# A hybrid transformer layer on eight cores: a new order of the steps in four engine queues, with ones products added

### Which function is being tuned?

```python
def reference(...):          # x is (1, 1024, 256)
    x = x + attn_a(layernorm(x))      # ternary weights, decayed causal heads
    x = x + ffn(layernorm(x))         # 8 experts, the top 2 mixed
    x = x + attn_b(layernorm(x))      # features of q and k, causal, chunks of 64
    x = x + ffn(layernorm(x))
    return x

def ffn(x):
    p, idx = top_k(softmax(x @ router_w + router_b), 2)
    gates = einsum('bsk,bske->bse', p / sum(p), one_hot(idx, 8))
    expert_out = gelu(einsum('bsh,ehd->ebsd', x, expert_w) + expert_b)
    return einsum('bse,ebsd->bsd', gates, expert_out) @ out_w + out_b

def attn_b(x):
    q = (q @ fq1_w.T + fq1_b) * (q @ fq2_w.T + fq2_b)       # k likewise
    o = inter + intra                                       # linear attention, 16 heads of 16
    o = o * rsqrt(mean(o * o, -1) + 1e-5) * norm_w          # per head: a square root
    return o @ wo.T
```

### Which lines change?

All four queues become plain lists in another order, without the loops over `s`. TensorE gets `fill` (6, 4 and 16 ones products in the set-up), `keep_array` (twice 4, between the last tiles) and 18 instead of 9 products in the third `warm_up`. The values of the last tile go to `EX` instead of `KB` and wait for a GELU that has read `EX`, not for the features. On ScalarE a `gelu_table` stands between the GELUs of the first tile and `root_table` behind those of the third; none stands around `roots_b` any more. In the tail `tanh(8)` comes behind the first GELU. Helpers that are not shown are as they were.

```diff
@@ -286,6 +286,10 @@
 
             return u if u <= OWN_U else u + 1
 
+        def values_of(u):
+
+            return KB[:, 0:D] if u < NT - 1 else EX[:, 0, 0:D]
+
         block = ctx.enter_context(nc.Block())
...
@@ -673,7 +659,7 @@
 
                 since(act, k_G, u if u < OWN_U else u - 1)
                 n = ORDER[u]
-                act.activation(v_own if u == OWN_U else v_b, KB[:, 0:D], ACT.Copy,
+                act.activation(v_own if u == OWN_U else v_b, values_of(u), ACT.Copy,
                                scale=c[:, C_VALID + n:C_VALID + n + 1]).then_inc(b_vcopy, 1)
 
...
+            gelu_table()
+            gelu(0, 3)
+            hi_x(1)
...
+            gelu(2, 3)
+            root_table()
+            tanh(3)
+            hi_a(2)
+            gelu(3, 0)
...
             copy_values(7)
-            root_table()
             squares_b()
             roots_b()
-            gelu_table()
-            hi_z(LAST)
-            hi_x(LAST)
-            tanh(LAST)
-            gelu(LAST, 0)
-            gelu(LAST, 1)
-            gelu(LAST, 2)
-            gelu(LAST, 3)
-            hi_a(LAST)
+            hi_z(8)
+            hi_x(8)
+            gelu(8, 0)
+            tanh(8)
+            gelu(8, 1)
+            gelu(8, 2)
+            gelu(8, 3)
+            hi_a(8)
 
         @block.tensor
...
@@ -792,6 +827,14 @@
                 pe.wait_ge(s_ones, 1)
                 for _ in range(n):
                     pe.matmul(S[:, 0:P], ones[:], ones[:], start=True, stop=True)
+
+            def fill(n):
+                for _ in range(n):
+                    pe.matmul(TF[:, D:D + P], ones[:], ones[:], start=True, stop=True)
+
+            def keep_array(n):
+                for _ in range(n):
+                    pe.matmul(GB[:, D:D + P], ones[:], ones[:], start=False, stop=False, skip_group_check=True)
 
             def keep_clock(n):
...
@@ -1042,9 +1085,12 @@
                 project_b(KB[:, D:2 * D], W_K2).then_inc(k_proj, 1)
 
             def values_b(u):
-
-                pe.wait_ge(k_f, pair_of(u) + 1)
-                project_b(KB[:, 0:D], W_V).then_inc(b_v, 1)
+                if u == NT - 1:
+
+                    pe.wait_ge(f_gelu, GROUPS * (NT - 1) + 3)
+                else:
+                    pe.wait_ge(k_f, pair_of(u) + 1)
+                project_b(values_of(u), W_V).then_inc(b_v, 1)
 
             def own_queries():
...
@@ -1079,109 +1125,213 @@
                                      skip_group_check=True)
                 last.then_inc(b_inter, 1)
 
+            sum_magnitudes(0)
             warm_up(4)
-            sum_magnitudes(0)
             warm_up(6)
+            sum_magnitudes(1)
             turn_h(0)
-            warm_up(9)
+            warm_up(18)
             turn_h(1)
             project(0)
+            fill(6)
             turn_h(2)
-            sum_magnitudes(1)
             project(1)
+            state_products(0)
             turn_qk(0)
-            state_products(0)
+            turn_h(3)
             project(2)
+            state_products(1)
             turn_qk(1)
-            state_products(1)
-            state_products(2)
+            fill(4)
             turn_qk(2)
             fold(0)
+            state_products(2)
             scores(0, 0)
-            turn_h(3)
             fold(1)
             scores(0, 1)
-            for s in range(NT + 2):
...
+            fill(16)
+            heads(0)
+            project(3)
+            sums(0)
+            project_out(0)
+            turn_qk(3)
+            state_products(3)
+            scores(1, 0)
+            turn_h(4)
+            project(4)
+            scores(1, 1)
+            turn_x(0)
...
+            values_b(4)
+            keep_array(4)
+            turn_b(5)
+            router(7)
+            experts(7, 0)
+            turn_a(6)
+            project_k(5)
+            mix_out(6)
+            values_b(5)
+            experts(7, 1)
+            own_queries()
+            experts(7, 2)
+            own_turns()
+            experts(7, 3)
+            turn_b(6)
+            project_k(6)
+            turn_a(7)
+            scores(8, 0)
+            state_b(4)
+            mix_out(7)
+            values_b(6)
+            heads_own(0)
             state_b(6)
             turn_b(7)
-            heads_own(0)
+            scores(8, 1)
             project_k(7)
+            values_b(7)
+            keep_array(4)
+            state_b(7)
             heads_own(1)
-            values_b(7)
-            state_b(7)
+            inter_b()
             keep_clock(3)
-            inter_b()
             keep_clock(8)
             turn_z()
-            project_out(LAST)
+            project_out(8)
             keep_clock(9)
-            turn_x(LAST)
+            turn_x(8)
             router(8)
-            experts(LAST, 0)
-            experts(LAST, 1)
-            experts(LAST, 2)
-            experts(LAST, 3)
+            experts(8, 0)
+            experts(8, 1)
+            experts(8, 2)
+            experts(8, 3)
             keep_clock(5)
-            turn_a(LAST)
             keep_clock(2)
-            mix_out(LAST)
+            turn_a(8)
+            mix_out(8)
             keep_clock(1)
...
@@ -1492,142 +1642,243 @@
             pad_values()
             magnitudes(0)
             magnitudes(1)
-            statistics(0)
+            mean_magnitude(0)
             negative_decays()
-            mean_magnitude(0)
-            centred(0)
             scaled_weights(0)
+            clipped_weights(0)
             scaled_weights(1)
             magnitudes(2)
+            statistics(0)
+            centred(0)
             variances(0, 1)
-            clipped_weights(0)
+            mean_magnitude(1)
+            scaled_weights(2)
             clipped_weights(1)
-            scaled_weights(2)
+            clipped_weights(2)
+            statistics(1)
+            statistics(2)
             ternary(0)
-            clipped_weights(2)
+            centred(1)
+            scaled_weights(3)
             lo_h(0)
             ternary(1)
-            statistics(1)
-            centred(1)
-            statistics(2)
             ternary(2)
             statistics(3)
             centred(2)
+            clipped_weights(3)
+            variances(1, 4)
+            statistics(4)
+            centred(3)
             lo_h(1)
-            variances(1, 4)
-            centred(3)
+            causal_decay()
+            add_state(0)
             lo_h(2)
-            mean_magnitude(1)
+            statistics(5)
+            expert_differences(0)
             sum_weights()
-            add_state(0)
-            statistics(4)
-            statistics(5)
+            add_state(1)
+            centred(4)
+            centred(5)
             statistics(6)
-            scaled_weights(3)
+            add_state(2)
+            folded_lo(0)
             statistics(7)
-            expert_differences(0)
-            add_state(1)
+            mask(0, 0)
+            lo_h(3)
+            expert_lo(0)
             expert_differences(1)
-            causal_decay()
-            add_state(2)
             router_differences()
-            folded_lo(0)
-            expert_lo(0)
-            mask(0, 0)
-            variances(4, NT)
             output_norm()
+            mask(0, 1)
+            variances(4, 8)
+            ternary(3)
+            expert_differences(2)
+            lo_z(0)
+            expert_differences(3)
+            norm_sums(0)
+            residual_a(0)
+            add_state(3)
+            stats_x(0)
+            lo_h(4)
+            mask(1, 0)
+            norm_x(0)
+            centred(6)
+            mask(1, 1)
+            add_state(4)
+            expert_lo(1)
             mixture_lo()
-            expert_differences(2)
-            mask(0, 1)
-            centred(4)
-            for s in range(NT + 2):
```

More of the change, by code:

```diff
@@ L433, in _ @@
             decayed_k(2)
-            expert_differences(0)
             own_heads(1)
-            expert_differences(1)
+            causal_decay()
+            own_heads(2)
+            expert_lo(0)
+            roots(4, 8, 2)
+            expert_lo(1)
+            decayed_k(3)
+            norms(0)
+            unit_channel()
+            expert_differences(1)
+            root_x(0)
+            decayed_q(1)
+            own_heads(3)
+            biased_x(0)
+            decayed_k(4)
             expert_differences(2)
-            causal_decay()
@@ L484, in _ @@
+            decayed_q(2)
+            norms(1)
+            expert_lo(3)
+            root_x(1)
+            biased_x(1)
+            decayed_k(6)
+            own_heads(5)
+            norms(2)
+            decayed_q(3)
+            biased_x(2)
+            root_x(2)
+            decayed_q(4)
             root_b(0)
-            root_x(2)
-            biased_x(2)
             norms(3)
             keys(0)
+            own_heads(6)
+            root_b(1)
             decayed_q(5)
-            root_b(1)
+            biased_x(3)
@@ L497, in _ @@
```

(457 more changed lines are left out.)

138 lines of the change are left out of this document (15 added, 123 removed).

### What does the profiler show before the change?

How to read it: one execution, slowest core, us unless ns; L and a number is a source line. 1 busy time by engine, 2 the same in 40 slices (tenths; PEclk the granted TensorE clock), 3 DMA queues, 4 the chain that set the end, 5 groups by cost and what they waited for, 6 DMA issues and landing times.

```text
span 225.6 us, 4307 instructions; the slowest of 8 cores (218.4 to 225.6 us)
## 1 busy us (share of the span) xinstructions
PE 194.0 (86%) x1530; PEld 168.2 (75%) x1530; DVE 162.6 (72%) x437; ACT 83.6 (37%) x204; POOL 61.0 (27%) x89
## 2 busy tenths in 40 slices
PE   4658478398989899999999999999969899988793
PEld 4648467296867788698896988988949679987583
DVE  4685969966777858998889979978787776104562
ACT  2485806143963741333413313314231241033140
POOL 1013797625028204205304042050040302100200
PEclk9999959669999999999999999999988999557999
DMA  5899920000000000000000000000000000000000
GB/s 150 266 312 301 299 88 1 0 3 0 3 1 0 3 0 1 3 0 3 0 4 1 0 3 0 3 0 3 1 0 0 0 3 0 3 0 0 0 1 23
DMA packets 3956, 8.36 MB, mean 37 GB/s; under 512 B 480, under 2 KB 1760, under 8 KB 3680
## 3 DMA queue, kind: packets, MB, share of 16 engines
q1 hardware_dynamic: 3936, 8.10, 11.7%
HBM read 7.96 MB, written 0.13 MB: 36 GB/s over the span
## 4 chain that ended last, share of the span: by engine, by line
issue 34%; PE 33%; POOL 9%; DVE 7%; DMA 7%; SPq 6%; ACT 3%; POOLq 0%; DVEq 0%
PE EX L991 9%; DMA wk_n<-in_wk 7%; PE KB L1030 6%; SPq L302 2%; PE TA L923 2%; PE S L888 2%; PE S L799 2%; PE TA L910 2%; PE TF L1009 2%; PE EX L823 2%; POOL wproj_f L377 2%; PE GB L1071 1%; DVE pr L1265 1%; POOL r2m L365 1%; SPq L304 1%
## 5 line engine op out<-in xcount | busy, mean ns | idle before, releaser
L1367 DVE SCALAR_TENSOR_TENSOR wout_f<-hb,gates,wout_f 128x256 f32<-128x256 f32 x63 | 32.2, 511 | 4.8 <-ACT hb L634 2.6
L991 PE MATMUL EX<-we_hi,x_hi 128*128 128x512 f32 x72 | 30.6, 425 | 1.6 <-ACT x_hi L622 1.1
L634 ACT ACTIVATE hb<-EX 128x512 f32<-128x512 f32 x36 | 21.4, 596 | 28.3 <-PE EX L991 28.3
L991 PE MATMUL EX<-we_lo,x_hi 128*128 128x512 f32 x72 | 28.9, 402 | 0.0
L991 PE MATMUL EX<-we_hi,x_lo 128*128 128x512 f32 x72 | 28.9, 402 | 0.0
L365 POOL TENSOR_TENSOR r2m<-u,mhalf 128x1 f32<-128x1 f32 x8 | 4.4, 550 | 67.5 <-DVE u L1272 67.5
L1265 DVE TENSOR_TENSOR pr<-S,decay 128x1024 f32<-128x1024 f32 x16 | 19.5, 1219 | 1.8 <-PE S L888 1.8
L888 PE MATMUL S<-qT,kT 32*128 32x128 f32 x256 | 19.4, 292 | 0.2 <-DVE pr L1265 0.2
L888 PEld LDWEIGHTS S<-qT,kT 32*128 32x128 f32 x256 | 16.4, 195 | 2.2 <-issue 0.8
L991 PEld LDWEIGHTS EX<-we_hi,x_hi 128*128 128x128 f32 x72 | 13.7, 190 | 5.2 <-issue 1.7
L1030 PE MATMUL KB<-wb_hi,h_hi 128*128 128x256 f32 x52 | 16.7, 321 | 0.7 <-ACT we_f L676 0.6
(11 more groups left out here) (228 smaller groups left out, 481.7 us busy)
## 6 DMA issues: line engine op xcount, KB each, us to landing
we_f<-in_wexp SPq DMA_DIRECT2D x2, 1024.0 KB, 13.9
xs<-in_x SPq DMA_DIRECT2D x1, 896.0 KB, 10.6
wqkv_f<-in_wqkv SPq DMA_DIRECT2D x2, 384.0 KB, 4.2
rw<-in_rows SPq DMA_DIRECT2D x1, 644.0 KB, 16.2
sbd<-in_wlast SPq DMA_DIRECT2D x2, 256.0 KB, 8.9
kT<-in_wlast SPq DMA_DIRECT2D x2, 256.0 KB, 9.4
c<-in_cst SPq DMA_DIRECT2D x1, 330.5 KB, 6.9
wproj_f<-in_wproj SPq DMA_DIRECT2D x1, 256.0 KB, 7.0
```

The source lines that it names most:

```text
L634: act.activation(hb[:, g, :], EX[:, g % 2, :], ACT.Gelu_apprx_tanh).then_inc(f_gelu, 1)
L991: last = pe.matmul(EX[:, g % 2, :], h[:, P * k:P * k + P], w[:, k, group(g)], start=(k == 0 and i == 0), stop=(k == KH - 1 and i == 2))
L1367: dve.scalar_tensor_tensor(out=acc[:, e % 2, :], in0=h, scalar=gates[:, e:e + 1], in1=acc[:, (e + 1) % 2, :], op0=ALU.mult, op1=ALU.add).t ...
```

### How fast was the old version?

| | us |
|---|---|
| median of 3 runs | 227.81 |
| lowest and highest run | 227.69, 239.15 |
| profiled execution, its own time | 227.34 |
| span of its slowest core (core 1) | 225.6 |
| spans of its eight cores | 218.4 to 225.6 |
| busy in the span: TensorE, VectorE, ScalarE, GpSimd | 194.0, 162.6, 83.6, 61.0 |

### Faster or slower?

The kernel now needs 3.6% less time.

| | before | after |
|---|---|---|
| median, us | 227.69 (5 runs) | 218.79 (5 runs) |
| lowest and highest | 225.61, 239.15 | 218.45, 222.21 |
| spans of the eight cores in the profile, us | 218.4 to 225.6 | 211.4 to 220.3 |
| granted clock, mean of the span | 0.930 to 0.969 | 0.974 to 1.000 |

The medians differ by 8.9 us. The ratio is 0.9638, with a 95% interval of 0.959 to 0.9686: faster by 3.6%. In some executions of either kernel one die has a lower granted clock and the time is some per cent longer; the ratios leave these out, the medians and ranges in microseconds do not. I had forecast 224.0 us, and a range that began at 216.5. The profiled execution after took 222.21 us, more than the other runs: two of its cores took 82.9 and 80.7 us for the set-up, where the other six took 75.6 to 77.3.

What follows compares the result with a forecast made beforehand. The prediction took TensorE to bound the kernel, with gains only at the ends: 227.8 - 3 (set-up) - 3 (tail) - 0.4 (values in `EX`) + 2.6 (table loads) = 224.0 us, range 216.5 to 230.

Steps and rivals of the forecast that it cites:

- the steady stretch: Where the order changes, TensorE's busy time was said to fill the span, so a new order only moves stalls; no gain counted.
- Set-up, counted at 3 us: 20 to 60 us: earlier masking of decays, `fill` in waits and more real work between stages give back about 3 us.
- Masking earlier and packing real work: Set-up: decays masked earlier and more real work between the stages, with `fill` in the waits, together about 3 us.
- the 16 ones products ahead of the first heads: Set-up: they take some 4 us, as long as the 3.29 us wait for masked scores, so the gain stays about 3 us.
- Tail, counted at 3.4 us won and 2.6 lost: 190 to 210 us: 3 from steps moved ahead and `keep_array`, 0.4 from values in `EX`, against 2.6 for two table loads.
- 6 us to save: Tail: some 6 us if the high clock held, less 2 for eight products; counted as 3, as the drop may stay.
- The values of the last tile in `EX`: Tail: without the wait for the features, they were worth another 0.4 us.
- Table loads, counted at 2.6 us on the tail and hidden in the middle: `roots_b` and the last GELU each load automatically, 1.28 us each on the tail's chain; the middle pair is mostly hidden.
- where an automatic load stands: Tail: an automatic load was said to come behind its step's wait, so both loads of 1.28 us counted, 2.6 us.

### Why was the prediction wrong in size and right in direction?

The main cause of the 8.9 us is the new order of the real steps, and more than half of its gain lies in the first 80 us. Without any added ones product the changed order took 218.08 us, as fast as the changed kernel with its 218.79. With the changed order up to about 130 us on TensorE and the old order behind it, the kernel took 222.41. The stretch up to the first tile's `turn_a` on TensorE, here the set-up, fell from 81.7 to 77.2 us, and to 78.0 without the products (medians of the eight cores); that from there to the eighth tile's `turn_a`, the middle, from 101.2 to 99.1; the rest, the tail, from 39.1 to 37.5.

The order works in two ways. It shortens the set-up at the same clock, and it leaves TensorE fewer long stalls, so that the high clock holds. The second part can be had in another way: the ones products alone, in the old order, brought 2.4%, and the withheld clock (the length times one less the granted clock) fell there from 6.5 to 1.6 us in the set-up, from 2.0 to 0 in the middle and from 3.9 to 2.2 in the tail. From that kernel to the changed one, both with most of the clock held, the three parts fell by 3.7, 0.7 and 0.3 us (medians of the cores). So in the set-up most of the gain is order, and in the middle and the tail most of it is clock.

**What bounds the kernel.** The prediction said that a new order can only move stalls in the steady stretch, and gave it nothing. That step failed. The middle fell by 2.1 us, from 101.2 to 99.1, and by 3.1 to 98.1 in the kernel with the table loads put back. Before, TensorE was not full there: on core 2 it was busy 96.37 of 101.08 us. It stood still twice within 3 us near 165 us, and behind that the clock was low. In the new order, two waits of this length stand almost 10 us apart. Before, and then after, core 2:

```profile
164.74 0.44 PE L964 MATMUL TF<-c,wq_n 128*128 128x128 f32 x2 [1.11 <-DVE wq_n L1325]
...
166.50 0.76 PE L991 MATMUL EX<-we_hi,x_hi 128*128 128x512 f32 x1 [1.11 <-ACT x_hi L622]
```

```profile
165.18 0.36 PE L1052 MATMUL TF<-wout_hi,a_hi 128*128 128x256 f32 x1 [0.96 <-DVE a_lo L1522]
...
174.89 0.36 PE L1073 MATMUL KB<-wb_hi,h_hi 128*128 128x256 f32 x1 [1.05 <-DVE h_lo L1551]
```

Windows of the kernel before, core 2 first (stretch, its length, busy us and count of TensorE, its weight loads, VectorE, ScalarE and GpSimd, and then the granted clock), then core 4, which idled as long and kept its clock:

```profile
163.00:166.00 3.00, 1.28 (x7) 0.60 (x5) 2.45 (x6) 0.79 (x3) 2.10 (x3) 1.00 0.00 0
166.00:169.00 3.00, 2.50 (x6) 2.04 (x7) 2.58 (x7) 0.36 (x2) 0.00 (x0) 0.53 0.00 0
```

```profile
163.00:166.00 3.00, 0.85 (x5) 0.42 (x4) 2.45 (x6) 1.15 (x3) 1.84 (x3) 1.00 0.00 0
166.00:169.00 3.00, 2.92 (x18) 2.57 (x19) 2.72 (x11) 0.16 (x2) 0.00 (x0) 1.00 0.00 0
```

Core 2 took 101.1 us for the middle and core 4 took 99.9. With the ones products put into the old order, all eight cores kept the clock there and took 99.8. So about 1.2 us of the 2.1 are clock, and 0.8 are order. The 0.8 are what is left after the 1.0 that the table loads cost.

**Set-up, counted at 3 us, measured 4.5.** Masking earlier and packing real work was named rightly, but the term was too small, and what kept it small was wrong: the prediction held it down because the 16 ones products ahead of the first heads take as long as the wait they fill. They did fill it, 3.84 us for 3.78, but the gain does not hang on them: without any of the products the set-up still fell to 78.0. TensorE in the old kernel, core 2, timeline:

```profile
28.32 0.71 PE L823 MATMUL EX<-bd,wq_n 128*128 128x128 f32 x4 [3.09 <-DMA wk_n<-in_wk]
...
41.75 1.93 PE L910 MATMUL TA<-pr,vz 128*32 128x128 f32 x32 [3.78 <-DVE pr L1265]
```

and after:

```profile
27.18 1.06 PE L833 MATMUL TF<-ones 128*128 128x128 f32 x8
...
36.35 3.84 PE L833 MATMUL TF<-ones 128*128 128x128 f32 x32
40.12 1.08 PE L953 MATMUL TA<-pr,vz 128*32 128x128 f32 x32
```

The idle stretches of 3.09 and 3.78 us are gone, and the heads take 1.08 us for 1.93. In the Trainium skill, page "TensorE: Matmul & The Clock Gate", section "What's actually happening", a hardware monitor sets the clock by how busy the array has recently been; the trace agrees on this core, with a granted clock of 0.50 in 30 to 35 us and again in 40 to 45 us, behind the two idle stretches of before, and of 1.00 in the whole set-up after. But clock is not the larger part here. With the ones products in the old order, two cores had the full clock through their set-up and still took 82.3 and 80.5 us. By contrast the changed order without the products withheld 3.1 us of clock and took 78.0. What the order does is seen from the first tile's heads to the end of the set-up: 39.9 us before (41.75 to 81.67), 39.1 in the first of those two with the full clock (43.28 to 82.34), 37.2 after (40.12 to 77.28) and 37.5 without the products on a core that kept the clock there (39.97 to 77.47). The rest is ahead of the first heads, which start at 41.7 us before and at 40.0 after (medians).

**Tail, counted at 3.4 us won and 2.6 lost, measured 1.6 won.** The net is near by luck: both terms were too large, and they stood against each other. With the high clock held for most of it, the old tail already took 37.3 us on two cores, and 37.5 on four with the ones products added, as the changed one did; the longest took 41.3. So there were not 6 us to save but 0 to 4, by core. The values of the last tile in `EX` were not tried alone; since the tail at a like clock did not get shorter, no gain of theirs is seen.

**Table loads, counted at 2.6 us on the tail and hidden in the middle, measured 0.6 on the tail and 1.0 in the middle.** The step that failed is the one on where an automatic load stands. The prediction took from the first load of the kernel that an automatic load comes behind the wait of its step, and so counted both loads of the tail in full. The load for the last GELU began at 200.09 us, right behind the activation before it, and was over before its input was there. The root's load also started right behind the squares, and only its last 0.6 us showed. In the middle, the load by hand was followed by two automatic ones, 3 times 1.28 us, and the middle took 99.1 us with them and 98.1 without. In the Trainium skill, page "ScalarE: Activation LUTs", section "Table sets: the hidden batching unit", functions of different sets, called in turn, cost a load each; the trace agrees with three loads in 4.4 us, for the root that was asked for, the tanh and the GELU; with no root asked for between them, the tanh and the GELUs ran without a load.

**The sum.** The terms of the prediction, 3 + 3.4 - 2.6, make 3.8 us; measured were 4.5 + 2.1 + 1.6 = 8.2 of the median core's span, and 8.9 of the time. The missing 4.4 of the span are the middle (2.1), the set-up (1.5) and the tail's terms (0.8).

**What stays open.** Whether the added ones products cost or bring anything in the new order: the times were 218.79 with them and 218.08 without, with intervals that overlap, and the span of the middle core (the median of the eight) over all executions was 214.7 with them and 213.1 without, which speaks for a cost. Without the last eight of them alone it was 215.4, which speaks for keeping those. Which of the many moved steps of the set-up carries its gain was not taken apart further.

### What carries over to other kernels?

When all queues are reordered at once, cut both traces at a step that both orders share, and take lengths and clock of each part per core; the page's mean hides that the middle moves too. Products of ones hold the clock and were worth 2.4%, some 5 us, where the order leaves TensorE idle, but an order without those stalls got 4% without them. Keep hand-made table loads next to the functions that need them: one request in the wrong place made three loads and cost 1.0 us in a stretch that looked far from ScalarE's limit.

### What did the runs show of the hardware?

- One table load asked for in the middle of GELUs was followed by loads for the tanh and for the GELU, 1.28 us each. The first activation behind a load began within 0.02 us of its end (105.50 behind 104.20 + 1.28).
- The automatic load ahead of the last GELU and that ahead of the last root stood ahead of the wait for their input; the first one of the kernel stood behind a wait.
- The same tail program took 37.3 to 41.6 us on the cores of one execution, with the mean granted clock of that stretch between 0.94 and 0.83. This was in the kernel without the added ones products.
- Two waits of 1.11 us within 3 us were followed by the low level on core 2 and not on core 4, with the same program and nearly the same waits (busy 1.28 and 0.85 of 3 us).
- In the kernel before, a 12-product key projection took 1.42 us at the high level and 2.56 us in a stretch with a mean clock of 0.66.
